# A decoder layer's attention stages: a new order of the jobs on all five queues, with other lags and PSUM banks

## What was changed

The same jobs stand in all five lists, in another order and with other lags. Many lags differ by one only because the list begins at another point of the cycle (`t1_0` with lag 1 at the end of TensorE's list is the same as lag 2 at its head). `BANK` has other numbers for many of the jobs. Code, waits, buffers (`BUFS`) and sizes are as before.

```diff
--- before.py
+++ after.py
@@ -63,32 +63,37 @@
 
 
 SCHEDULE = {
-    "pe": [("vo", 3), ("o1_0", 2), ("s3_0", 4), ("qx", 3), ("o1_1", 2), ("to1_0", 2), ("sx", 3), ("tm_0", 4),
-        ("s3_1", 4), ("turn_h2", 6), ("to1_1", 2), ("turn_px", 3), ("v3", 4), ("pvx", 3), ("qk1_0", 0),
-        ("s3t_0", 4), ("tm_1", 4), ("out1", 2), ("qk1_1", 0), ("s1_0", 1), ("logits", 6), ("s3t_1", 4),
-        ("turn_lg", 6), ("out3", 5), ("s1_1", 1), ("pv3_0", 4), ("v1", 0), ("turn_h", 3), ("pv3_1", 4), ("t1_0", 1),
-        ("turn_x1", 2), ("t1_1", 1), ("q3", 3), ("k3", 3)],
-    "act": [("exp3_02", 5), ("exp3_03", 5), ("lgc", 7), ("exp3_10", 5), ("sq_h", 4), ("exp3_11", 5), ("exp3_12", 5),
-        ("norm_h", 4), ("exp3_13", 5), ("pvc_0", 5), ("exp1_0", 2), ("h_hi", 4), ("exp1_1", 2), ("pvc_1", 5), ("sq_h2", 6), ("t1e_0", 2),
-        ("x1_hi", 3), ("q3_0e", 4), ("q3_1e", 4), ("t1e_1", 2), ("k3_0e", 4), ("k3_1e", 4), ("norm_h2", 6),
-        ("x_hi", 0), ("qxe", 3), ("o1hi_0", 2), ("expx", 3), ("h2e", 6), ("pxe", 3), ("o1hi_1", 2),
-        ("o3_hi", 5), ("v3e", 4), ("ctx_hi", 2), ("exp3_00", 4), ("exp3_01", 4)],
-    "dve": [("o1lo_0", 3), ("maxx", 4), ("qs_0", 5), ("max3_1", 5), ("recx", 4), ("o1lo_1", 3), ("z2", 4),
-        ("bn2", 4), ("qs_1", 5), ("qk1_0e", 1), ("y1", 3), ("o3_lo", 6), ("bn1", 3), ("qk1_1e", 1),
-        ("max1_0", 2), ("sub1_0", 2), ("lge", 7), ("x3", 6), ("max1_1", 2), ("sub1_1", 2), ("e3_0", 5),
-        ("v1e", 1), ("h_lo", 4), ("e3_1", 5), ("r3_0", 5), ("den1_0", 2), ("x1_lo", 3), ("den1_1", 2), ("r3_1", 5), ("voe", 3),
-        ("o1e_0", 2), ("max3_0", 4), ("o1e_1", 2)],
-    "pool": [("root2", 5), ("norm_x2", 5), ("root1", 4), ("root_h", 5), ("norm_x1", 4), ("res_bias", 3),
-        ("root_h2", 7), ("sum", 7), ("o3e_0", 6), ("x_lo", 1), ("o3e_1", 6), ("ctx_lo", 3)],
-    "sp": [("load_ctx", 3), ("store_v1", 2), ("store_sum", 7), ("load_k1", 2), ("load_q1", 2), ("load_v1", 2), ("store_h2t", 7),
-        ("store_q1", 1), ("load_x", 0), ("load_res", 2), ("store_h2", 6)],
+    "pe": [
+        ("t1_0", 2), ("turn_x1", 3), ("q3", 4), ("t1_1", 2), ("k3", 4), ("o1_0", 2), ("vo", 3), ("s3_0", 4),
+        ("qx", 3), ("o1_1", 2), ("to1_0", 2), ("sx", 3), ("tm_0", 4), ("s3_1", 4), ("to1_1", 2), ("turn_h2", 6),
+        ("turn_px", 3), ("v3", 4), ("pvx", 3), ("logits", 6), ("s3t_0", 4), ("qk1_0", 0), ("tm_1", 4), ("out1", 2),
+        ("s3t_1", 4), ("qk1_1", 0), ("s1_0", 1), ("s1_1", 1), ("pv3_0", 4), ("out3", 5), ("turn_lg", 6),
+        ("turn_h", 3), ("pv3_1", 4), ("v1", 0),],
+    "act": [
+        ("o1hi_1", 3), ("h2e", 7), ("pxe", 4), ("o3_hi", 6), ("v3e", 5), ("ctx_hi", 3), ("lgc", 7), ("exp3_00", 5),
+        ("exp3_01", 5), ("exp3_02", 5), ("exp3_03", 5), ("exp3_10", 5), ("exp3_11", 5), ("sq_h", 4), ("exp3_12", 5),
+        ("exp3_13", 5), ("norm_h", 4), ("exp1_0", 2), ("h_hi", 4), ("pvc_0", 5), ("exp1_1", 2), ("pvc_1", 5),
+        ("t1e_0", 2), ("x1_hi", 3), ("q3_0e", 4), ("t1e_1", 2), ("q3_1e", 4), ("k3_0e", 4), ("k3_1e", 4),
+        ("x_hi", 0), ("sq_h2", 6), ("qxe", 3), ("norm_h2", 6), ("o1hi_0", 2), ("expx", 3),],
+    "dve": [
+        ("max3_0", 5), ("o1e_1", 3), ("o1lo_0", 3), ("maxx", 4), ("qs_0", 5), ("max3_1", 5), ("recx", 4),
+        ("o1lo_1", 3), ("z2", 4), ("bn2", 4), ("qs_1", 5), ("qk1_0e", 1), ("y1", 3), ("bn1", 3), ("qk1_1e", 1),
+        ("o3_lo", 6), ("max1_0", 2), ("sub1_0", 2), ("max1_1", 2), ("sub1_1", 2), ("x3", 6), ("lge", 7),
+        ("den1_0", 2), ("h_lo", 4), ("e3_0", 5), ("r3_0", 5), ("v1e", 1), ("e3_1", 5), ("x1_lo", 3), ("r3_1", 5),
+        ("den1_1", 2), ("o1e_0", 2), ("voe", 3),],
+    "pool": [
+        ("norm_x2", 5), ("root1", 4), ("root_h", 5), ("norm_x1", 4), ("x_lo", 1), ("root_h2", 7), ("o3e_0", 6),
+        ("o3e_1", 6), ("res_bias", 3), ("sum", 7), ("ctx_lo", 3), ("root2", 4),],
+    "sp": [
+        ("store_sum", 8), ("load_v1", 3), ("store_q1", 2), ("load_x", 1), ("load_ctx", 3), ("load_res", 3),
+        ("store_v1", 2), ("store_h2t", 8), ("load_k1", 2), ("store_h2", 7), ("load_q1", 2),],
 }
 BANK = {
-    "qk1_0": (5,), "qk1_1": (4,), "v1": (6,), "s1_0": (7,), "t1_0": (3,), "o1_0": (7,), "to1_0": (7,),
-    "s1_1": (5,), "t1_1": (0,), "o1_1": (6,), "to1_1": (6,), "out1": (6,), "turn_x1": (2,), "qx": (5,),
-    "vo": (4,), "sx": (4,), "turn_px": (5,), "pvx": (7,), "turn_h": (5,), "q3": (1,), "k3": (6,), "v3": (4,),
-    "s3_0": (0, 1, 2, 3), "tm_0": (6,), "s3t_0": (0, 1, 2, 3), "pv3_0": (7,), "s3_1": (0, 1, 2, 3),
-    "tm_1": (4,), "s3t_1": (0, 1, 2, 3), "pv3_1": (4,), "out3": (6,), "turn_h2": (7,), "logits": (5,), "turn_lg": (5,),
+    "qk1_0": (4,), "qk1_1": (6,), "v1": (6,), "s1_0": (7,), "t1_0": (7,), "o1_0": (7,), "to1_0": (7,),
+    "s1_1": (5,), "t1_1": (1,), "o1_1": (6,), "to1_1": (6,), "out1": (5,), "turn_x1": (5,), "qx": (5,),
+    "vo": (6,), "sx": (5,), "turn_px": (5,), "pvx": (7,), "turn_h": (1,), "q3": (0,), "k3": (2,), "v3": (4,),
+    "s3_0": (0, 1, 2, 3), "tm_0": (4,), "s3t_0": (0, 1, 2, 3), "pv3_0": (4,), "s3_1": (0, 1, 2, 3), "tm_1": (7,),
+    "s3t_1": (0, 1, 2, 3), "pv3_1": (3,), "out3": (6,), "turn_h2": (7,), "logits": (5,), "turn_lg": (7,),
 }
 BUFS = {"ctx_t": 2, "x_res": 1, "x1": 1, "vo": 1, "x2": 5, "v3": 2}
```

## What the kernel has to compute

```python
x = layernorm(x + attn(x, Wq, bq, Wk, bk, Wv, bv, Wo, bo))   # attn: 16 heads of 16 channels; reshape makes it (32, 128, 256)
x = layernorm(x + xattn(ctx_1024, ctx_1024, x, ...))          # one head of 256 channels
# ffn(X):
h = rmsnorm(X, norm1_w)
q, k, v = h @ wq, h @ wk, h @ wv                              # 16 heads
X = X + softmax(q k^T / 4) v @ wo
h2 = rmsnorm(X, norm2_w)
topw, topi = top_k(softmax(h2 @ router_w), 2)
moe = swiglu(h2, shared) + sum_over_chosen(topw * swiglu(h2, expert))
x = layernorm(x + ffn(x))                                     # ffn returns X + moe
```

## The kernel as it stood

| what | value |
|---|---|
| median of 3 runs | 1107.71 us |
| the profiled execution's own time | 1107.43 us |
| its span | 1105.6 us |
| TensorE matmul busy (PE) | 1006.2 us, 91% |
| VectorE busy (DVE) | 838.6 us, 76% |
| ScalarE busy (ACT) | 675.1 us, 61% |
| GpSimd busy (POOL) | 506.3 us, 46% |
| mean share of the 16 DMA engines in queue 1 | 43.0% |

### One profiled run, no edit

How to read it: one execution, slowest core, us unless ns; L and a number is a source line. 1 busy time by engine, 2 the same in 40 slices (tenths; PEclk the granted TensorE clock), 3 DMA queues, 4 the chain that set the end, 5 groups by cost and what they waited for, 6 DMA issues and landing times. The chain is left out here.

```text
span 1105.6 us, 30332 instructions
## 1 busy us (share of the span) xinstructions
PE 1006.2 (91%) x11710; PEld 939.2 (85%) x11710; DVE 838.6 (76%) x1564; ACT 675.1 (61%) x1435; POOL 506.3 (46%) x525
## 2 busy tenths in 40 slices
PE   5789999999999999998765889999999999999984
PEld 4678888888888888887654889999999999999984
DVE  2767888888888888887665895878888888886445
ACT  2246556667655667666654333777777777775335
POOL 4254454455454455445321022566766556563222
PEclk9999999999999999999986999999999999999998
DMA  7864354544554444441312314689887777761973
GB/s 204 159 104 85 58 106 77 109 101 84 107 107 87 100 104 81 94 88 40 106 36 86 73 34 154 226 247 359 261 277 264 239 271 240 272 239 53 209 172 114
DMA packets 273711, 161.22 MB, mean 146 GB/s; under 512 B 213473, under 2 KB 238945, under 8 KB 272929
## 3 DMA queue, kind: packets, MB, share of 16 engines
q1 hardware_dynamic: 262576, 127.62, 43.0%
q0 software_dynamic: 9408, 29.18, 10.0%
q10 hardware_dynamic: 1584, 2.49, 0.7%
HBM read 120.54 MB, written 38.70 MB: 144 GB/s over the span
## 5 line engine op out<-in xcount | busy, mean ns | idle before, releaser
L1884 POOL DMA_INDIRECT kept_weights<-h_scratch,source_row x71 | 99.1, 1396 | 122.2 <-DVE tok_lo L1733 84.5
L1893 POOL DMA_INDIRECT results_scratch<-kept_late,result_row x71 | 95.0, 1339 | 50.5 <-ACT kept_late L1449 33.3
L1431 ACT ACTIVATE act_hi<-prod 128x512 fp32r<-128x512 f32 x94 | 59.3, 631 | 75.9 <-DVE prod L1744 74.5
L687 ACT ACTIVATE p3t<-psum 128x512 f32<-128x512 f32 x128 | 68.7, 596 | 48.0 <-PE psum L533 48.0
L1744 DVE TENSOR_TENSOR prod<-kept_weights,up 128x512 f32<-128x512 f32 (+1 forms) x112 | 71.6, 640 | 26.1 <-PE up L1315 14.4
L1402 ACT ACTIVATE we_hi<-w_raw 128x1024 fp32r<-128x1024 f32 x81 | 85.7, 1058 | 5.4 <-PE down L1337 5.4
L961 POOL TENSOR_TENSOR ctx_lo<-ctx_t,ctx_hi 128x512 fp32r<-128x512 f32 x16 | 20.5, 1283 | 124.9 <-ACT ctx_hi L597 124.9
L875 DVE TENSOR_REDUCE max<-psum 128x16 f32<-128x2048 f32 x32 | 73.2, 2287 | 5.0 <-PE psum L519 4.7
L1424 ACT ACTIVATE kept_weights<-gate 128x512 f32<-128x512 f32 (+1 forms) x112 | 62.3, 556 | 24.0 <-PE gate L1315 22.8
L1753 DVE TENSOR_TENSOR act_lo<-prod,act_hi 128x512 fp32r<-128x512 f32 x94 | 65.7, 699 | 13.7 <-ACT act_hi L1431 13.4
L378 PE MATMUL psum<-kept_room,x_hi 128*128 128x512 f32 (+1 forms) x256 | 61.5, 363 | 11.9 <-POOL x_lo L957 11.9
(11 more groups left out here) (335 smaller groups left out, 3455.7 us busy)
## 6 DMA issues: line engine op xcount, KB each, us to landing
w_raw<-in_w_gate SPq DMA_DIRECT2D x27, 512.0 KB
w_raw<-in_w_up SPq DMA_DIRECT2D x27, 512.0 KB
w_raw<-in_w_down SPq DMA_DIRECT2D x27, 512.0 KB
raw_gate<-in_w_gate SPq DMA_DIRECT2D x13, 512.0 KB
passed<-in_w_up SPq DMA_DIRECT2D x13, 512.0 KB
passed<-in_w_down SPq DMA_DIRECT2D x13, 512.0 KB
x_t<-in_x_t SPq DMA_DIRECT2D x16, 256.0 KB, 3.4
q_scratch<-qk SPq DMA_DIRECT2D x16, 256.0 KB, 2.4
```

What stands on the lines that cost most here:

```text
L687: act.activation(p3t[:, a, 4 * j:4 * j + 4, :], bank[f"s3t_{a}"][:, 512 * j:512 * (j + 1)].rearrange("p (h n) -> p h n", h=4), ACT.Exp)\
L1431: act.activation(act_hi[:, n % 2, h * FH:(h + 1) * FH, :], prod[:, h, :].rearrange("p (f n) -> p f n", f=FH), ACT.Copy).then_inc(act_hi_do ...
L1884: pool.indirect_dma_start(out=slot_rows[:, i % 2, j, :], out_offset=None, in_=by_token, in_offset=bass.IndirectOffsetOnAxis(ap=source_row[ ...
L1893: pool.indirect_dma_start(out=scratch["results"], out_offset=bass.IndirectOffsetOnAxis(ap=result_row[:, at:at + 1], axis=0), in_=y_rows[:, ...
```

## Timing with the edit

New time over old: 0.988, so faster.

| | before | after |
|---|---|---|
| median of 3 runs | 1107.71 us | 1094.2 us (1093.94 to 1094.6) |
| ratio to before | | 0.988, 95% interval 0.9857 to 0.9902 |
| span of the profiled execution | 1105.6 us | 1092.1 us |
| period of one iteration, mean of pairs 3 to 12 | 32.92 us | 31.85 us |
| last router logits of pair 15 on the DVE | 594.3 us | 579.8 us |

The kernel is 13.5 us faster. The period is read from the starts of the same job in successive iterations: max3_0 starts at 310.18 us and again at 343.09 us before, and at 301.52 and 333.38 us after. Single periods in the even part differ by 0.01 us, seldom by more.

The account below looks back on a forecast made before the run. TensorE was taken to bound phase A's even part, its idle mostly tm_0's wait; 0.6 to 1.19 us times 16 pairs is 10 to 19 us, less a few; 1107.7 less 14 is about 1094 us, range 1086 to 1105.

Parts of the forecast that it names:

- TensorE sets the pace, and only its idle can be won: Phase A, even part: TensorE busy 96.5 us of 100, the DVE 83.6; a new order can win only some 3.5%.
- tm_0 shared its PSUM bank with o1_1, and another bank is worth 0.6 us: At tm_0: bank 6 is held until o1e_1 has read o1_1; bank 4, read long before, gives 0.6 us.
- the two causes: Of tm_0's 1.19 us wait per iteration: bank 6 shared with o1_1, and the DVE starting the maximum late.
- The DVE is one to two microseconds late, and the new order brings it on time: At max3_0 on the DVE: it should start one to two microseconds earlier against TensorE, removing the rest of tm_0's wait.
- three reasons: For an earlier max3_0: v1 between turn_h and s3_0 on TensorE, den1_0 earlier on the DVE, x3 after both sub1.
- New waits of tenths at moved banks; a few microseconds off for fill and drain: Phase A: a few microseconds off the sum, for fill and drain pairs and new waits of tenths at moved banks.
- The sum: Wait at tm_0 in phase A: 0.6 to 1.19 us times 16 pairs, 10 to 19 us won.
- the bank users that the prediction named: Jobs with moved banks: vo behind v1e and t1_1 behind h_lo, expected to bring new waits of tenths.
- The way to a slower kernel: At turn_h or h_hi, h_lo: TensorE held 1.5 us an iteration, 24 us back, 1118 us; slower by over 0.2%: 9%.

## Afterwards

### Why the prediction was right

The measured 1094.2 us is the predicted 1094. The cause of the gain is one wait: before, TensorE stood idle in every iteration ahead of tm_0, the transpose of the attention maxima, because VectorE (the DVE) computed the maxima too late. The waits view lists 1.19 us an iteration; from the start of the job before (sx) to that of tm_0 it was 2.22 us, and 0.90 us after the change. That wait is zero after, and one iteration fell from 32.92 to 31.85 us. The job that made the DVE late is above all den1_0: moved alone, it brought the kernel before from 1107.76 to 1096.97 us.

**TensorE sets the pace, and only its idle can be won.** Right for the even part of phase A. With 0.89 us of extra matmuls an iteration put ahead of tm_0 the kernel before kept its period of 32.92 us (1109.48 us in all), since the work filled the idle; the kernel after went from 31.85 to 32.75 us (1106.35 us in all).

**tm_0 shared its PSUM bank with o1_1, and another bank is worth 0.6 us.** Right for the kernel before, where tm_0 in another bank alone took 0.54 us from the period and gave 1100.26 us. But in the new order it is not needed: the kernel after with tm_0 back in bank 6 took 1095.18 us. Nor do the two causes simply add up: in the kernel before the bank saves 0.54 us of a period, behind the move of den1_0 only 0.37 us (31.99 to 31.62), and in the new order 0.05 us (31.90 to 31.85).

**The DVE is one to two microseconds late, and the new order brings it on time.** The size was right: the maximum began 1.94 us after its scores were done, and 0.07 us after the change. The prediction named three reasons, and they are very unequal. den1_0, a reduction and a reciprocal of 1.0 us in all, is the main one: moved into DVE idle time it takes 1.0 us from the lag and 0.92 us from the period by itself. Put back in the new order it costs the whole gain (1107.77 us), though not by its lateness alone: the lag grew by 0.74 us, and the copy of the maxima, which now met other GpSimd instructions, took 1.91 us in place of 0.75. v1's place on TensorE carries 0.4 us of the lag; put back in the new kernel it cost 8.3 us, but by small waits at q3 and out3, while tm_0 had no regular wait. The place of x3 wasn't tried alone; some 0.5 us of the 1.87 are left for it and the rest of the order (an estimate: 1.87 less 1.0 and 0.4).

**New waits of tenths at moved banks; a few microseconds off for fill and drain.** The sum was 16 pairs times 0.6 to 1.19 us, less a few. Here the forecast was lucky to come within 0.2 us, since its parts differ from those measured. The wait was larger than listed, 1.32 us. Neither of the bank users that the prediction named, vo and t1_1, shows a listed wait in the even part, but logits starts 0.28 us later behind pvx than qk1_0 did there, in every iteration; no row names that, and whether it is a wait isn't known. Fill and drain took nothing off: the eleven periods between pair 1 and pair 12 gave 11.5 us, and with the rest it was 14.5 us at the last logits. The end is only 13.5 us earlier, because phase B, whose code is the same, lost about 1 us with a lower granted clock (0.85 against 0.91 of full speed in 20 us of it).

**What the prediction passed over.** It read TensorE's and the DVE's lists and tm_0's bank, and treated the other lists as free. They were not: with ScalarE's, GpSimd's and SyncE's lists old the kernel took 1107.33 us, because out1 now waited for the reader of bank 5, lgc, behind four exponentials; lgc alone in its new place brought back 1096.7 us. With the old banks as well it took 1160.45 us, with waits for three bank readers, of which lgc's was the largest. The forecast held because the bank table and lgc had been moved to suit, not because these places didn't matter.

**The way to a slower kernel.** The fear was that turn_h, with v1 no longer ahead of it, would hold TensorE. It didn't: norm_h ended at 320.65 us and turn_h started at 322.14, with 1.5 us to spare, and the matmuls behind it show no wait.

### What to carry to other kernels

When one engine is nearly full and a single wait holds its idle, look at what the late engine does just before the awaited job, and move a job from there into a place where that engine is idle anyway; here the move of one job of 1.0 us gave 10.8 us by itself, against 13.5 us for the whole new order. A bank table belongs to an order: here the new TensorE and DVE orders cost 53 us more with the old table than with the new one, four times what the whole change won. So follow for each moved bank who reads it last and where that reader stands in its own queue. Filling a suspected idle with harmless work, in both kernels, shows cheaply which engine sets the pace. And when a wait is worth tenths of a microsecond, measure from the start of one job to the start of the next: a list of waits leaves the small ones out, and its idle time read low here even for the large one (1.19 us for 1.32).

### What the runs showed of the hardware

A DVE copy from SBUF to SBUF was slowed by GpSimd. Alone, the pair of copies of the maxima takes 0.36 us; where GpSimd ran additions and products between SBUF tiles at the same time, it took 0.75 us in the kernel after and 1.91 us with den1_0 put back. The traces of all 14 kernels hold 448 such pairs of copies: the 373 during which no GpSimd instruction ran took 0.36 us, and the 75 during which one ran took 0.54 to 2.04 us and ended 0.07 to 0.23 us after the end of a GpSimd instruction. The maximum before it, which reads PSUM, took 2.28 us in all of them. This agrees with the Trainium skill, "SBUF — State Buffer", section "Who interferes with whom": a copy in a two-port mode and a GpSimd instruction exclude each other, and the second to start is blocked until the first ends, while a reduction isn't touched. That this copy runs in such a mode, no trace shows. It goes with GpSimd's list: in each of the five kernels with the new one 15 of the 32 pairs of copies were long, and in the nine with the old one, three of which have the new TensorE and DVE orders, none was. No run moved the GpSimd work alone. In the kernel after the longer copy costs nothing, since tm_0 has 0.80 us of slack; it costs as soon as the DVE is late.

With v1 put back in the new kernel, gaps of 0.07 to 0.3 us on TensorE made up 0.75 us an iteration, and the waits view named next to none of them; only the distances from start to start showed them. Two small edits to the kernel before (den1_0 earlier, and another bank for tm_0) likewise took 1.3 us from its period (32.92 to 31.62), more than the 1.19 us of idle that was listed, and just what the distance from sx to tm_0 lost (2.22 to 0.90 us).

The granted clock of TensorE differed between executions of the same phase B code: in one stretch of 20 us it averaged 0.91 or 0.92 of full speed in four kernels and 0.84 to 0.86 in ten, between its two levels of 1.2 and 2.4 GHz, and phase B took 511.3 to 511.6 us in the four and 512.1 to 513.6 us in the ten.
